# First chunk of eight rows instead of sixteen, and first-layer sums moved, in a two-layer CIN kernel

## The diff under test

Chunk 0 of 16 rows becomes two chunks of 8 rows, and both are arranged by selection matmuls; the groups share two PSUM banks in place of five. Chunk 1's selection is issued after slot 1, its contractions after slot 5. The slots of the first three tiles are in another order, with three wide banks of tile 0 in tile 0's own period. Six gathers are issued in each of the tiles 1 to 4, and the warming matmuls drop from 12 to 6. The full-precision relu of x1 is written to SBUF, over the part of w2f that has been used, and not to PSUM; contractions wait for that write and no longer for the difference and the sum. The sums over d of the first six chunks are made in tiles 16 to 21. One chunk of 32 rows (chunk 5) no longer has two of its pairs in split form.

```diff
-WHOLE = 5
+WHOLE = 6
-CHUNK_ROWS = [2 * TR] * 4 + [4 * TR] * 6
+NEAR = 2
+CHUNK_ROWS = [TR] * NEAR + [2 * TR] * 3 + [4 * TR] * 6
+X1_AT = [MAXC - TR * D] * NEAR + [0] * (NQ - NEAR)
-FIRST = 5
+FIRST = 6
+KEPT_BANK, OTHER_BANK = [0, RING - 1], [1, Z2]
+FIRST_PERIODS = ["CCCCWWW", "CWCWCWCWWW", "CWCWCWC"]
 PERIOD = "WCWWCWCWCW"
-NEXT_MULTIPLY_AT = [7] * KT
-NEXT_AT = [11] * KT
+SELECT_AT = 1
+NEXT_MULTIPLY_AT = [0, 11]
+NEXT_AT = [5, 16]
+NEXT_TURN_AT = [5, 15]
+NEXT_KEEP_AT = [5, 16]
+NEXT_RELU_AT = [5, 17]
+NEXT_SPLIT_AT = [3, 15]
-WARM = 11
-NEAR = 4
-LAST_LOW_AT = 1
+WARM = 6
+LOW_W2_AT = {0: 2, 1: 3, 3: 4}
+for q in range(FIRST):
+    plan("sum_x1", SLOT0[TILE0[FIRST + 1] + q] + 5, q)
-PER_PERIOD = [4] + [5] * 7 + [2, 4, 3, 2] + [4, 3, 2, 2] * 5
+PER_PERIOD = [4] + [6] * 4 + [5] * 3 + [2, 2, 2, 1] + [4, 3, 2, 2] * 5
@@ sync
-            sp.wait_ge(near, 16 * NEAR)
-            sp.wait_ge(gathered[0], 16 * (GATHERS[0] - NEAR))
-            for i in range(FIRST_LOADS, PIECES):
-                load_w2(i)
+            for q in range(NEAR):
+                sp.wait_ge(gathered[q], 16 * GATHERS[q])
+                for i in [FIRST_LOADS] if q == 0 else range(FIRST_LOADS + 1, PIECES):
+                    load_w2(i)
@@ scalar: relu_x1
-                act.activation(x1h[:, u, 0:n], ps[:, X1, 0:n], ACT.Relu, bias=b1c[:, :]).then_inc(high_set, 1)
-                act.wait_ge(high_set, q + 1)
-                act.activation(ps[:, X1, 0:n], ps[:, X1, 0:n], ACT.Relu, bias=b1c[:, :]).then_inc(x1_set, 1)
+                act.activation(x1h[:, u, X1_AT[q]:X1_AT[q] + n], ps[:, X1, 0:n], ACT.Relu, bias=b1c[:, :]).then_inc(high_set, 1)
+                act.wait_ge(w2_low, pieces_under(q))
+                act.activation(whole_x1(q), ps[:, X1, 0:n], ACT.Relu, bias=b1c[:, :]).then_inc(x1_set, 1)
@@ scalar: before the slots
-            for i in range(EARLY_PIECES):
-                high_w2(i)
-            for g in range(KEPT):
-                keep_tile(g)
-            keep_x0(0)
-            high_w2(EARLY_PIECES)
+            high_w2(0)
+            keep_tiles(0)
+            high_w2(1)
             act.wait_ge(b1_in, 16)
             relu_x1(0)
-            for i in range(EARLY_PIECES + 1, PIECES):
-                high_w2(i)
+            keep_x0(0)
+            high_w2(2)
+            high_w2(3)
+            keep_tiles(1)
+            high_w2(4)
@@ vector: before the slots
-            for i in range(EARLY_PIECES):
-                low_w2(i)
+            low_w2(0)
             for e in range(KT):
-                multiply_first(e)
-            low_w2(EARLY_PIECES)
+                multiply_near(0, e)
+            low_w2(1)
             split_x1(0)
-            sum_x1(0)
-            for i in range(EARLY_PIECES + 1, PIECES - 1):
-                low_w2(i)
@@ tensor
+            def select(q):
+                pe.wait_ge(gathered[q], 16 * GATHERS[q])
+                if q > 0:
+                    pe.wait_ge(x0_set, q)
+                each = GATHERS[q] * D
+                for g in range(GROUPS):
+                    at, i = (KEPT_BANK[q], g) if g < KEPT else (OTHER_BANK[q], g - KEPT)
+                    for j in range(PER):
+                        n = min(each, cols(q) - j * each)
+                        dst = ps[0:KR, at, i * cols(q) + j * each:i * cols(q) + j * each + n]
+                        mm = pe.matmul(dst, pick[:, g, j, :], emb[:, GATHER0[q] * D:GATHER0[q] * D + n], start=True, stop=True)
+                    if g in (KEPT - 1, GROUPS - 1):
+                        mm.then_inc(picked, 1)
@@ tensor: contract
-                    wait(pe, z1_set, q)
-                    wait(pe, low_set, q)
+                    wait(pe, x1_set, q)
```

More of the change, by code:

```diff
@@ L91 @@
 SLOT0 = []
+wide = []
 for p in range(NT):
@@ L94 @@
     chain = [(p, n) for n in CHAIN]
[L95 to L99, removed]
+    wide += [(p, n) for n in wide_of(p)]
+    for kind in FIRST_PERIODS[p] if p < len(FIRST_PERIODS) else PERIOD:
+        SLOTS.append((chain if kind == "C" else wide).pop(0))
+    assert not chain
 SLOT0.append(len(SLOTS))
@@ L110 @@
 PIECES = 5
-EARLY_PIECES = 2
 FIRST_LOADS = 2
@@ L186 @@
         for e in range(KT):
-            plan("multiply", NEXT_MULTIPLY_AT[e] if q == 0 else at((MULTIPLY_AT if q == 1 else AHEAD_MULTIPLY_AT)[e]), (q + 1, e))
+            plan("multiply", NEXT_MULTIPLY_AT[q] if q < 2 else at((MULTIPLY_AT if q == 2 else AHEAD_MULTIPLY_AT)[e]), (q + 1, e))
     else:
@@ L197 @@
         plan("low_pair_first", TILE0[q] + 2, (q + 1, HALVES[1]))
-    ats = NEXT_AT if q == 0 else [at(k) for k in (FIRST_AT if q + 1 < FIRST else SPLIT_AT if q + 1 == FIRST else SPREAD_AT)]
+    ats = [NEXT_AT[q]] * KT if q < 2 else [at(k) for k in (FIRST_AT if q + 1 < FIRST else SPLIT_AT if q + 1 == FIRST else SPREAD_AT)]
     for e, k in zip(order_of(q + 1), ats):
         plan("contract", k, (q + 1, e))
-    turn = at(TURN_X0_AT) if q > 0 else 10
+    turn = at(TURN_X0_AT) if q > 1 else NEXT_TURN_AT[q]
     plan("turn_x0", turn, q + 1)
-    plan("keep_x0", turn + 2, q + 1)
-    plan("relu_x1", ats[-1] + 1, q + 1)
-    plan("split_x1", ats[-1] + (1 if q + 1 < FIRST else 2), q + 1)
+    plan("keep_x0", turn + 2 if q > 1 else NEXT_KEEP_AT[q], q + 1)
+    plan("relu_x1", ats[-1] + 1 if q > 1 else NEXT_RELU_AT[q], q + 1)
+    split = ats[-1] + (1 if q + 1 < FIRST else 2) if q > 1 else NEXT_SPLIT_AT[q]
+    plan("split_x1", split, q + 1)
+    if q + 1 >= FIRST:
+        plan("sum_x1", split, q + 1)
+for q in range(FIRST):
+    plan("sum_x1", SLOT0[TILE0[FIRST + 1] + q] + 5, q)
 for t in range(NT):
@@ L212 @@
     plan("layer1_z1", at, m)
-SHARED, SHARED_GROUPS = [1, 2], [1, 3]
-SHARED_AT = 14
+SHARED, SHARED_GROUPS = [2, 3], [1, 3]
+SHARED_AT = {9: 2, 20: 3}
 EARLY_GATHERS = 12
-PER_PERIOD = [4] + [5] * 7 + [2, 4, 3, 2] + [4, 3, 2, 2] * 5
+PER_PERIOD = [4] + [6] * 4 + [5] * 3 + [2, 2, 2, 1] + [4, 3, 2, 2] * 5
 PACED = 8
@@ L295, in cin_kernel @@
         rows_set = sem("rows_set")
-        near = sem("near")
         gathered = [sem(f"gathered{q}") for q in range(NQ)]
@@ L356, in piece, with whole_x1, pieces_under @@
             return slice(FIELD0[i * PIECE_BANKS] * S, FIELD0[(i + 1) * PIECE_BANKS] * S)
+        def whole_x1(q):
+            return w2f[:, ROW0[q] * D:ROW0[q] * D + cols(q)]
+        def pieces_under(q):
+            return sum(FIELD0[i * PIECE_BANKS] * S < ROW0[q] * D + cols(q) for i in range(PIECES))
         def halves_before(q, e):
@@ L362, in loads @@
         def loads(q):
-            return (q + 1) // 2
+            return q // 2
         def chunks_of_rows(n):
@@ L393, in shifted @@
         def shifted(q, g):
-            start = ((q - 1) * 2 * M + START[g]) * LONG
+            start = ((q - NEAR) * 2 * M + START[g]) * LONG
             return bass.AP(fields.tensor, start, [[LONG, M], [STEP[g] * LONG, PER], [1, cols(q)]])
@@ L416, in _ @@
             sp.dma_start(lane0[:, 0, :], b2.rearrange("(a s) -> a s", a=1).broadcast_to([P, S])).then_inc(b2_in, 16)
-            sp.wait_ge(near, 16 * NEAR)
-            sp.wait_ge(gathered[0], 16 * (GATHERS[0] - NEAR))
-            for i in range(FIRST_LOADS, PIECES):
-                load_w2(i)
-            for q in range(1, NQ):
+            for q in range(NEAR):
+                sp.wait_ge(gathered[q], 16 * GATHERS[q])
+                for i in [FIRST_LOADS] if q == 0 else range(FIRST_LOADS + 1, PIECES):
+                    load_w2(i)
+            for q in range(NEAR, NQ):
                 u = q % 2
@@ L429, in _ @@
                     third = emb[j * M:(j + 1) * M, GATHER0[q] * D:GATHER0[q + 1] * D]
-                    sp.dma_start(fields[q - 1, :, j * each:(j + 1) * each].rearrange("(c i) n -> i c n", c=2),
+                    sp.dma_start(fields[q - NEAR, :, j * each:(j + 1) * each].rearrange("(c i) n -> i c n", c=2),
                                  third.unsqueeze(1).broadcast_to([M, 2, each])).then_inc(fields_out[u], 16)
                 sp.wait_ge(fields_out[u], 16 * PER * loads(q))
-                if q >= 2:
-                    wait_pairs(sp, q - 2, KT)
-                wait(sp, x0_turned, q - 1)
+                wait_pairs(sp, q - 2, KT)
+                sp.wait_ge(x0_turned, q - 1)
                 for g in range(GROUPS):
@@ L439, in _ @@
                         load_tile(q, g)
-                sp.dma_start(flat[:, u, 0:cols(q)], fields[q - 1, 0:M, 0:cols(q)]).then_inc(flat_in[u], 16)
-                if q == 1:
+                sp.dma_start(flat[:, u, 0:cols(q)], fields[q - NEAR, 0:M, 0:cols(q)]).then_inc(flat_in[u], 16)
+                if q == NEAR:
                     sp.dma_start(ones[:, :], rowsum).then_inc(ones_in, 16)
@@ L459, in gather @@
                         out=emb[:, c * D:(c + 1) * D], out_offset=None, in_=table,
-                        in_offset=bass.IndirectOffsetOnAxis(ap=rows[:, c:c + 1], axis=0)).then_inc(near if c < NEAR else gathered[q], 16)
+                        in_offset=bass.IndirectOffsetOnAxis(ap=rows[:, c:c + 1], axis=0)).then_inc(gathered[q], 16)
```

(92 more changed lines are left out.)

## The computation

```python
e = jnp.stack([tbl_0[ids[:, 0]], ..., tbl_38[ids[:, 38]]], axis=1)   # (B, M=39, D=16)

def _cin_layer(x0, xk, W, b):
    out = jnp.einsum('bhd,bmd,shm->bsd', xk, x0, W) + b[None, :, None]
    return jax.nn.relu(out)

x1 = _cin_layer(x0, x0, W1, b1)      # 128 maps
x2 = _cin_layer(x0, x1, W2, b2)      # 128 maps
z = jnp.concatenate([x1.sum(axis=-1), x2.sum(axis=-1)], axis=-1)
h = jnp.concatenate([z, dense_ctx], axis=1)
h = jnp.maximum(h @ W_top1 + b_top1, 0.0)
h = jnp.maximum(h @ W_top2 + b_top2, 0.0)
y = h @ W_top3
```

## Where the time went without the edit

| | before |
|---|---|
| time, median of 3 (us) | 328.89 (328.05 to 331.98) |
| the profiled execution: time, span (us) | 327.23, 325.4 |
| PE busy, share of the span | 310.5 us, 95% |
| DVE busy | 284.5 us, 87% |
| ACT busy | 239.4 us, 74% |
| POOL busy | 189.6 us, 58% |
| granted TensorE clock, all 8 cores | 1.000 |

### Its profile

One profiled execution on the slowest core, in us unless ns is written; L12 is line 12 of the kernel. 1 busy time (PEld: TensorE's weight loads), 2 busy tenths in 40 slices (PEclk: granted clock), 3 DMA queues, 4 the chain that ended last, 5 costly groups with the idle time before them and its releaser, 6 DMA issues.

```text
span 325.4 us, 5089 instructions; the slowest of 8 cores (321.4 to 325.4 us)
## 1 busy us (share of the span) xinstructions
PE 310.5 (95%) x1358; PEld 232.5 (71%) x1358; DVE 284.5 (87%) x756; ACT 239.4 (74%) x848; POOL 189.6 (58%) x204
## 2 busy tenths in 40 slices
PE   8968979998998999899999999999999999999997
PEld 3546657786666677677777778687777776788786
DVE  3449989999998988899889898999999988999992
ACT  1236467877667877797888787978797889888971
POOL 6836765567654988978858895878273531111110
PEclk9999999999999999999999999999999999999999
DMA  6453123115018302300150015000500000000000
GB/s 161 109 179 88 28 72 78 22 26 162 5 31 235 100 5 67 116 3 5 27 156 3 7 23 159 3 7 6 164 13 0 2 2 0 0 1 3 0 0 2
DMA packets 14588, 16.82 MB, mean 52 GB/s; under 512 B 4342, under 2 KB 9557, under 8 KB 14559
## 3 DMA queue, kind: packets, MB, share of 16 engines
q1 hardware_dynamic: 11159, 15.32, 16.1%
q0 software_dynamic: 2880, 0.69, 2.7%
q10 hardware_dynamic: 520, 0.48, 0.6%
HBM read 15.21 MB, written 1.26 MB: 51 GB/s over the span
## 4 chain that ended last, share of the span: by engine, by line
PE 71%; DVE 19%; issue 5%; ACT 3%; POOL 0%; DVEq 0%; another core or an unknown queue 0%; POOLq 0%; ACTq 0%
PE ps L911 18%; PE ps L918 16%; PE ps L912 16%; PE ps L843 10%; DVE lanes L721 9%; DVE lanes L733 7%; PE ps L924 4%; ACT ps L616 2%; PE ps L878 1%; DVE pair L646 1%; PE ps L855 1%; PE ps L869 1%; PE ps L838 1%; PE ps L825 1%; PE ps L840 1%
## 5 line engine op out<-in xcount | busy, mean ns | idle before, releaser
L616 ACT ACTIVATE ps<-ps,x 128x128 f32<-128x128 f32 x760 | 209.1, 364 | 56.6 <-PE ps L918 46.5
L911 PE MATMUL ps<-w2h,x1h 128*128 128x512 f32 (+1 forms) x320 | 146.0, 456 | 5.7 <-DVE lanes L733 3.2
L733 DVE TENSOR_TENSOR lanes<-ps,lanes 128x512 f32<-128x512 f32 x190 | 130.3, 686 | 12.6 <-ACT ps L616 7.9
L918 PE MATMUL ps<-w2h,x1l 128*128 128x512 f32 (+1 forms) x320 | 123.7, 388 | 0.8 <-DVE x1l L670 0.4
L912 PE MATMUL ps<-w2l,x1h 128*128 128x512 f32 (+1 forms) x320 | 123.6, 386 | 0.0
L458 POOL DMA_INDIRECT emb<-table,rows x90 | 94.0, 1045 | 32.5 <-issue 20.8
L721 DVE SCALAR_TENSOR_TENSOR lanes<-ps,x,lanes 128x128 f32<-128x128 f32 x360 | 101.5, 345 | 3.6 <-PE ps L918 2.6
L911 PEld LDWEIGHTS ps<-w2h,x1h 128*128 128x128 f32 x320 | 60.2, 188 | 32.0 <-DVE lanes L733 10.7
L912 PEld LDWEIGHTS ps<-w2l,x1h 128*128 128x128 f32 x320 | 60.4, 189 | 15.3 <-issue 7.7
L489 POOL TENSOR_TENSOR lanes<-lanes 128x256 f32<-128x256 f32 x31 | 23.3, 750 | 81.8 <-DVE lanes L733 81.4
L918 PEld LDWEIGHTS ps<-w2h,x1l 128*128 128x128 f32 x320 | 60.0, 188 | 13.9 <-DVE x1l L670 0.8
(11 more groups left out here) (58 smaller groups left out, 134.2 us busy)
## 6 DMA issues: line engine op xcount, KB each, us to landing
fac<-fields SPq DMA_DIRECT2D x30, 234.0 KB
w2f<-w SPq DMA_DIRECT2D x4, 512.0 KB
emb<-table,rows POOLq DMA_INDIRECT x90
fac<-fields SPq DMA_DIRECT2D x11, 117.0 KB
fields<-emb SPq DMA_DIRECT2D x18, 53.6 KB
wt1s<-wt SPq DMA_DIRECT2D x1, 768.0 KB, 6.7
wt2s<-wt SPq DMA_DIRECT2D x1, 512.0 KB, 6.9
fac<-fields ACTq DMA_DIRECT2D x4, 117.0 KB
```

What stands on the lines that cost most here:

```text
L616: act.activation(lane, lane, ACT.Copy, scale=x0[:, t, m:m + 1]).then_inc(scaled, 1)
L733: dve.tensor_tensor(own, bank(s), own, ALU.add).then_inc(added, 1)
L911: pe.matmul(dst, part_of_x1(x1h, t), w2h[:, w], start=True, stop=False)
L918: pe.matmul(dst, part_of_x1(x1l, t), w2h[:, w], start=False, stop=True).then_inc(bank_full, 1)
```

## Timing with the edit

The kernel now needs 3.8% more time.

The changed kernel took 342.64 us (median of 4 runs, 339.96 to 343.81) against 328.6 us (4 runs): slower, by a ratio of 1.038 with a 95% interval of 1.026 to 1.051. Ratios and intervals here leave out runs in which the cores of one die are longer and at a lower granted clock than those of the other (two of these four), and where nearly all runs of a kernel are such, the median of all is given without an interval.

What follows compares the result with a forecast made beforehand. VectorE was to lead after the head, then TensorE in the steady part. Of some 7 us sooner start, 5 to 6 were to remain after about 3 us given back: 328.9 - 5.7 = 323.2 us, range 318.5 to 328.0.

Steps and rivals of the forecast that it cites:

- The third gather is out 3.8 us sooner, so the first slot starts 7 us sooner.: Head: three gathers, not six, issued 1.27 us apart; first second-layer matmul near 17 us, some 7 us sooner.
- The 24.2 us from which the forecast counted: The head: the time before the first second-layer matmul in the kernel before, on which the change was said to act.
- Half the columns save 3 to 4 us.: Head: selection (3.22 us), pairs, contractions and relus work on half the columns, estimated to save 3 to 4 us together.
- About 3 us are given back, on VectorE.: After the earlier start: VectorE has more of W2 to split and seven more pair products, about 3 us in all.
- the leader: After the head, VectorE was taken to lead for a while: 9.90 of 10 us busy from 30 to 40 us.
- 5 to 6 of 7 us: Share of the 7 us sooner start expected to reach the steady part, where TensorE leads; tail as before.
- cheaper wide banks and moved sums: Tile 0's wide banks cost VectorE less (0.69 us against 4 times 0.345); the sums over d leave the head.
- The sums over d.: Moved from the head to a stretch where VectorE, busy 72.43 of 80 us, was said to have room.
- The other side.: VectorE's full queue holds the ring, or GpSimd's gathers deliver a chunk late: 330 us; slower by over 2%, chance 0.06.

## Afterwards

### Why the prediction was wrong

**The outcome and its main cause.** The forecast was 323.2 us; the kernel took 342.64 us, 14 us more than before. The main cause is TensorE's granted clock, which was 1.000 on all cores before: it falls to 1.2 GHz in the head on all eight cores, and again later on seven of them, around waits of TensorE that the change opened, and together with single engines that stand still this sets the slowest core. A slot is one second-layer bank; its first matmul's start is the mark. The slowest core (341.6 us) had the clock at 0.50 from 15 to 30 us, and in part near 55 and 90 us. The same kernel with ten warming matmuls and with the late load described below issued earlier takes 324.8 us on a core whose clock stays at 1.000 (below, an undisturbed core). Against that core the slowest one loses 3.3 us before slot 0, 4.2 in slots 0 to 14, 3.7 in slots 14 to 24 (2.2 of them by the late load) and 6.3 in slots 44 to 54, and gains 0.7 elsewhere. No run shows all of this repaired at once: with both repairs the kernel still takes 339.43 us, for the stalls on one die remain.

Two losses are on every core. Chunk 3's groups are loaded too late: with ScalarE's two loads issued before slot 17 and not before slot 20, slots 14 to 34, 27.7 to 29.8 us after the change and 19.2 to 19.8 before it, took 25.5 to 25.8 us, 2.2 us of gain at full clock and up to 4.4 where the clock had fallen too. And TensorE has more to do: with both repairs slots 0 to 34 take 41.5 us on an undisturbed core against 35.1 before, of which 3.2 us are a second selection, 1.8 us the contractions of one more chunk of half the size, and 1.3 us longer waits. Less the 2.7 us by which slot 0 starts sooner and 0.2 us later on, the undisturbed core ends 3.4 us behind the 321.4 us of before.

**"The third gather is out 3.8 us sooner, so the first slot starts 7 us sooner."** This step failed first. The gathers were issued as forecast, but the selection started only at 11.8 to 12.7 us, against 13.6 to 15.0 before, on the slowest core after 3.01 us of idle TensorE: while W1 and W2 were being loaded, with DMA engines 0.87 busy from 5 to 10 us, the third gather, issued by 7.0 us, was not there before 12. With about half the warming matmuls the clock fell in or right after this wait, so the selection took 5.56 us there instead of 3.22. Slot 0 began at 20.5 to 22.3 us against 21.0 to 24.2. With four warming matmuls put back alone, four undisturbed cores began it at 18.2 to 18.5 us: 3 us of gain were there, not 7. The 24.2 us from which the forecast counted also held a stall: on that core TensorE waited 2.19 us amid chunk 0's contractions, and the other seven began slot 0 at 21.0 to 22.3 us.

**"Half the columns save 3 to 4 us."** The contractions of chunk 0 did halve (3.27 us before; 1.81 us on an undisturbed core with ten warming matmuls and early loads). The selection did not: 30 records of 48 and 32 columns took 3.17 us there against 3.22 us for 30 of 96. So 1.5 us were saved there. Splitting the chunk therefore bought a second selection at full price, and doing that second one twice cost 5.0 us or more in slots 0 to 14 where 3.1 were added (the clock fell too), so it is on the path. The sum had left it out.

**"About 3 us are given back, on VectorE."** Too small, and mostly the wrong engine. Even on an undisturbed core with clock and load repaired, slots 0 to 54 took 59.7 us and not 53.4, 6.3 us more, of which TensorE's own added work is 5.1; VectorE's part is 1.2 us of longer waits for it (for its pair products 2.0 us against 1.0). The four undisturbed cores ended at 323.5 to 325.4 us, where the same four had 321.4 to 322.3 us before. The row from which VectorE was read as the leader (9.90 of 10 us) was one of a stretch that the change rebuilt. The forecast also kept 5 to 6 of 7 us after taking off 3; the rest was put down to cheaper wide banks and moved sums without a figure.

**The sums over d.** That they find room later was right: slots 54 to 304 take 222.2 us on the fastest core after and 222.4 us on the fastest before.

**The other side.** It was foreseen as VectorE's queue and a late chunk, 330 us with a chance of 0.06. A late chunk there was, but from the order of ScalarE's loads, not from GpSimd's gathers. The clock was in no sentence, though the diff halves the warming matmuls, and the gathers that they cover let the selection start only about 2 us sooner.

**Why the slow cores are slow.** In the head VectorE or ScalarE stands still for 2 to 6 us on some cores, for a releaser the profile does not name. The kernel before has such stalls too. On its core 7 ScalarE stood for 3.24 us, and TensorE had 3.27 us of contractions to do meanwhile:

```profile
18.20 3.27 PE L843 MATMUL ps<-pair,w1c 117*128 117x256 f32 x14
...
20.40 0.23 ACT L523 COPY x<-ps 128x78 f32<-128x78 f32 x1 [3.24 <-remote]
```

With a halved chunk TensorE has about half as much to bridge them with, and its clock then falls. With six filling matmuls added around chunk 0's contractions (to the kernel with ten warming matmuls, the early loads and chunk 5's five loads issued apart), slots 0 to 14 took 16.3 to 16.6 us on every core in place of up to 20.4, and the kernel took 337.37 us against 339.03 on the same chip although the cores of the undisturbed die began slot 0 4.4 to 7.2 us later. So the low clock is shown as a loss of up to 4 us in the head. By this the rule of the Trainium skill ("TensorE: Matmul & The Clock Gate", Why this matters for your kernels) to leave no idle gaps between bursts of matmuls agrees with the trace. But waits are not the whole of it. Without the filling matmuls, one core of the undisturbed die had TensorE busy 5.00 of 5 us from 10 to 15 us and 4.75 of the next 5, and its granted clock was 0.56 in the second stretch, behind a selection of 48 and 32 columns. How much of the falls is due to these narrower matmuls and how much to the waits, no run separates. What causes the stalls is open as well: loading two pieces of W2 later did not remove them, and spreading the five loads near 80 us removed ScalarE's stall there on one chip and not on another.

### What to carry to other kernels

Halving the first chunk brings the start forward only if its data is what the start waits for; read when the first gather lands, not when it is issued, and look for stages whose time does not shrink with the columns, because these are paid twice. When a table of slots is rebuilt, check for each early load that the engine that issues it reaches that place before the engine that needs it. Warming matmuls belong to the wait they cover: shorten one only with the other, and compare the table of all cores, since the slowest sets the time.

### What was not expected of the hardware

- The granted clock can fall while TensorE is shown as fully busy. During two selections in a row (60 records of at most 48 columns) it went from 1.00 (20 to 25 us, busy 5.00 of 5) to 0.52 (25 to 30 us, busy 5.00 of 5). One such selection alone, at 20.05 us on core 0 of the kernel with ten warming matmuls and early loads, left it at 1.00; but behind another one alone (12.09 to 15.28 us, with chunk 5's loads issued apart as well, core 1) it was 0.65 from 15 to 17 us, with TensorE busy 2.00 of 2.
- 30 matmul records took 3.17 us at 48 and 32 columns and 3.22 us at 96.
- Single engines stood still for 2 to 6.5 us, on cores of one die above all and differently from chip to chip, with no releaser in the profile; the longest were 6.5 us (ScalarE, with only chunk 3's loads moved) and 6.14 us.
